# Counting edges as steps, handing expert weights back in blocks, and idle products around the routing, in a GNN and mixture-of-experts kernel

**Profiler page.** How to read it: one execution, slowest core, us unless ns; L and a number is a source line. 1 busy time by engine, 2 the same in 40 slices (tenths; PEclk the granted TensorE clock), 3 DMA queues, 4 the chain that set the end, 5 groups by cost and what they waited for, 6 DMA issues and landing times.

```text
span 602.5 us, 9948 instructions
## 1 busy us (share of the span) xinstructions
PE 533.4 (89%) x3110; PEld 284.4 (47%) x3110; DVE 191.6 (32%) x600; ACT 160.6 (27%) x548; POOL 62.2 (10%) x87
## 2 busy tenths in 40 slices
PE   1867887889999999999799999999998999878883
PEld 1534554634345647544454555555553364334432
DVE  5997778382431020036752010111111011101100
ACT  1667778302111101100221122222222042202210
POOL 3000000012000000000002222221112102112011
PEclk9979999999999999999889999999999999999999
DMA  6159910100201001022679989999999999999990
GB/s 122 14 204 430 427 54 1 35 0 0 79 10 71 0 0 70 0 89 92 220 278 383 424 348 422 419 424 423 425 426 419 418 427 415 419 423 429 418 399 23
DMA packets 25214, 145.79 MB, mean 242 GB/s; under 512 B 10335, under 2 KB 12585, under 8 KB 16738
## 3 DMA queue, kind: packets, MB, share of 16 engines
q1 hardware_dynamic: 21986, 142.91, 58.6%
q0 software_dynamic: 3200, 2.50, 2.0%
HBM read 142.38 MB, written 4.72 MB: 244 GB/s over the span
## 4 chain that ended last, share of the span: by engine, by line
PE 58%; DMA 19%; DVE 8%; ACT 6%; issue 5%; ACTq 2%; POOL 1%; SPq 0%; DVEq 0%; POOLq 0%
DMA w<-in_L_ffn_W 18%; PE P L1033 12%; PE P L977 11%; PE P L858 9%; PE P L868 7%; PE P L877 4%; ACT H L558 3%; ACT H L552 3%; PE P L712 2%; PE P L996 2%; DVE stats L1175 2%; DMA XT<-normed_rows,C 1%; PE P L821 1%; PE P L820 1%; PE P L817 1%
## 5 line engine op out<-in xcount | busy, mean ns | idle before, releaser
L977 PE MATMUL P<-w,H 128*64 128x512 f32 x480 | 109.2, 603 | 13.4 <-DMA w<-in_L_ffn_W 13.4
L1033 PE MATMUL P<-w,FB 128*64 128x256 f32 x1024 | 116.0, 382 | 5.4 <-DMA w<-in_L_ffn_W 5.4
L644 ACT ACTIVATE FB<-P,FB 128x64 f32<-128x64 f32 x256 | 54.2, 360 | 147.2 <-PE P L996 147.2
L1033 PEld LDWEIGHTS P<-w,FB 128*64 128x64 f32 x1024 | 72.0, 137 | 43.7 <-issue 10.6
L1435 DVE COPY H<-P 128x512 f32<-128x512 f32 x32 | 22.1, 692 | 217.0 <-PE P L977 217.0
L712 PE MATMUL P<-H 125*125 125x500 bf16 x176 | 59.6, 416 | 18.5 <-ACT H L558 18.0
L977 PEld LDWEIGHTS P<-w,H 128*64 128x64 f32 x480 | 35.0, 139 | 79.0 <-issue 62.7
L1157 DVE TENSOR_SCALAR H<-iota,small 125x626 bf16<-125x626 f16 x176 | 60.0, 380 | 14.1 <-issue 8.9
L858 PE MATMUL P<-G,XT 128*125 128x512 f32 x120 | 52.0, 593 | 0.0
L712 PEld LDWEIGHTS P<-H 125*125 125x125 bf16 x176 | 25.2, 143 | 44.4 <-ACT H L558 30.9
L868 PE MATMUL P<-C,H 125*128 125x313 f32 (+1 forms) x160 | 42.4, 426 | 0.0
(11 more groups left out here) (297 smaller groups left out, 443.3 us busy)
## 6 DMA issues: line engine op xcount, KB each, us to landing
w<-in_L_ffn_W SPq DMA_DIRECT2D x62, 2048.0 KB, 28.0
G<-in_L_gnn_W SPq DMA_DIRECT2D x3, 1024.0 KB, 5.3
xs<-in_x SPq DMA_DIRECT2D x1, 1120.0 KB
out<-xs SPq DMA_DIRECT2D x5, 224.0 KB
normed_rows<-xn SPq DMA_DIRECT2D x5, 224.0 KB
G<-in_L_ffn_W SPq DMA_DIRECT2D x1, 1024.0 KB, 5.0
C<-in_L_ffn_W SPq DMA_DIRECT2D x1, 1024.0 KB, 5.0
xs<-in_L_ffn_W SPq DMA_DIRECT2D x1, 1024.0 KB, 7.0
```

The source lines that it names most:

```text
L644: g = nc.scalar.activation(hT[:, m, :], P[:, 3 + rd, c * SA:(c + 1) * SA], ACT.Gelu, bias=bT[b][:, m:m + 1])
L977: mm = nc.tensor.matmul(P[g * SA:(g + 1) * SA, h, :], xT[b][:, k, :], w1a[k][:, h, g], start=(k == 0), stop=(k == KD - 1))
L1033: mm = nc.tensor.matmul(P[g * SA:(g + 1) * SA, 7, 0:256], hT[:, m, :], w2_sb[b][:, m, g * 256:(g + 1) * 256], start=False, stop=(m == MH - 1))
```

**Starting point.**

| | before |
|---|---|
| median of 3 runs | 604.44 us (603.6 to 606.24) |
| profiled execution, own time | 604.25 us |
| its span | 602.5 us |
| PE (TensorE) busy | 533.4 us, 89% |
| DVE (VectorE) busy | 191.6 us, 32% |
| ACT (ScalarE) busy | 160.6 us, 27% |
| POOL (GpSimd) busy | 62.2 us, 10% |
| moved by DMA | 145.79 MB |

**Task.**

```python
# graph layers: adjacency with self loops, scaled on both sides
deg = segment_sum(ones, col); dis = rsqrt(deg)
msg = h[row] * (dis[row] * dis[col])[:, None]
agg = segment_sum(msg, col)            # = (scaled count matrix) @ h
...
# expert layer, in full: each token goes to one of E = 16 leaves
for d in range(4):
    logits = xf @ Wr[off:off + cnt].T + br[off:off + cnt]
    leaf = leaf * 2 + (take(logits, leaf) > 0)
onehot = one_hot(leaf, 16)
for w1, bb1, w2, bb2, m in zip(W1, b1, W2, b2, onehot.T):   # w1 512 x 2048, w2 2048 x 512, float32
    h = gelu(xf @ w1 + bb1)
    acc = acc + m[:, None] * (h @ w2 + bb2)
```

**Modification.** It does four things.

- Counting: D is no longer one-hot but a step: column n of an edge is +1 or -1 on either side of its target on ScalarE (one Sign), or 2 and 0 on VectorE (one comparison and a product). The block that is summed up is then a running sum over the targets, with one row more; the product that turns it multiplies by a matrix of halves with both signs (`unstep`) in place of the identity, which takes the differences of neighbouring rows. ScalarE writes three of the four D, VectorE one. The turning now comes with a row of the degrees, so the scaling by the target's degree is done as the block is copied into C, on VectorE.
- Weights: during the first tile W1's blocks are given back one by one, each reloaded with a 1 MB block of expert 3; expert 2's W2 follows in four pieces. The W1 of tile 5 goes into the space that tile 2's W1 has used, a third buffer.
- The last half of the last W2 comes as two transfers with a semaphore each.
- Four `keep_warm` products, whose results nobody reads, around the routing.

The diff, cut:

```diff
-ACT_D = 2
+ACT_D = 3
-FIXED = 3
+FIXED = 4
+        step_at = G[:, 640:640 + NCH * DW // 2].bitcast(F16).rearrange("p (t n) -> p t n", t=NCH)
+        unstep = H[:, 2392:2392 + NC]
...
 # SyncE, after the routing
+            for k in range(KD):
+                if k < KD - 1:
+                    sp.wait_ge(s_w1q, k + 1)
+                else:
+                    sp.wait_ge(s_h, 2)
+                sp.dma_start(w1_sb[0][:, k, :], w1_block(3, k)).then_inc(s_w1[0][k // 2], 16)
+            for q in range(4):
+                h, r = q // 2, q % 2
+                sp.wait_ge(s_l2, q + 1)
+                sp.dma_start(w2_sb[0][:, 4 * q:4 * q + 4, :],
+                             W2[2, h * HID // 2:(h + 1) * HID // 2, :].rearrange("(p m) n -> p m n", p=128)[:, 4 * r:4 * r + 4, :]).then_inc(s_w2[0][h], 16)
             sp.wait_ge(s_table, 1)
...
+            def load_w1_five():
+                e = expert(5)
+                for k in range(KD):
+                    j, r = k // 2, k % 2
+                    half_used(j, 2)
+                    sp.dma_start(w1_two[k], W1[bass.ds(e, 1), j * 256:(j + 1) * 256, :].rearrange("a (p r) n -> p (a r) n", r=2)[:, r, :]).then_inc(s_w1_two, 16)
...
+                    if end and h == 1:
+                        sp.dma_start(w2_sb[b][:, 8:12, :], w[:, 0:4, :]).then_inc(s_w2[b][1], 16)
+                        sp.dma_start(w2_sb[b][:, 12:16, :], w[:, 4:8, :]).then_inc(s_w2_end, 16)
-            load_w1(4, 0, user=0)
-            load_w2(2, 0)
-            load_w1(3, 1, user=1)
+            load_w1(4, 1, user=1)
             load_w2(3, 1)
+            load_w1_five()
             load_w2(4, 0)
-            load_w1(5, 1, user=3)
+            load_w1(6, 0, user=3)
             load_w2(5, 1)
+            load_w1(7, 1, user=4)
+            load_w2(6, 0)
+            load_w2(7, 1)
...
 # ScalarE, per step of the counting
-                    for j in range(ACT_D):
-                        near = nc.scalar.activation(sqd[0:NC, j, :], iota[0:NC, even:even + DW], ACT.Square,
-                                                    bias=ef[0:NC, 1, j, bass.ds(lo_g + u, 1)], scale=-1.0)
-                    near.then_inc(s_near, 1)
-                    act.wait_ge(s_near, base + u + 1)
                     for j in range(ACT_D):
                         act.wait_ge(s_used, (base + u) * RING + j + 1)
-                        nc.scalar.activation(D[0:NC, j, :], sqd[0:NC, j, :], ACT.Relu, bias=ones[0:NC, 0:1], scale=-1.0).then_inc(s_dhot, 1)
+                        nc.scalar.activation(D[0:NC, j, :], step_at[0:NC, t, :], ACT.Sign, bias=ef[0:NC, 1, j, bass.ds(lo_g + u, 1)],
+                                             scale=-1.0).then_inc(s_dhot, 1)
+            def root_degree(t):
+                nc.scalar.activation(disr[t % 2], P[0:NC, 2 * (t % 3) + 1, 128:128 + DW], ACT.Sqrt, bias=ones[0:NC, 0:1]).then_inc(s_sq, 1)
-                nc.scalar.activation(ct[t % 2][:, 0:GROUP], P[0:NC, b0, 0:GROUP], ACT.Copy, scale=dis_c[0:NC, t:t + 1])
+                nc.scalar.activation(ct[t % 2][:, 0:GROUP], P[0:DW, b0, 0:GROUP], ACT.Copy)
...
 # TensorE
             def turn_block(t):
-                    tr = nc.tensor.transpose(P[0:NC, 2 * (t % 3) + m // 4, (m % 4) * NC:(m % 4 + 1) * NC],
-                                             ct[t % 2][:, m * NC:(m + 1) * NC], ident[0:NC, 0:NC])
+                nc.tensor.matmul(P[0:NC, b0 + 1, 0:NC], ct[t % 2][:, 4 * NC:5 * NC], unstep[0:DW, :], start=True, stop=True)
+                deg = ct[t % 2][:, GROUP + LAST - 1:GROUP + LAST]
+                nc.tensor.matmul(P[0:NC, b0 + 1, 128:128 + NC], deg.to_broadcast([DW, NC]), unstep[0:DW, :], start=True, stop=True)
+                nc.tensor.matmul(P[0:NC, b0 + 1, 128 + NC:128 + DW], unstep[0:DW, :], deg, start=True, stop=True).then_inc(s_deg, 1)
+                for m in range(4):
+                    tr = nc.tensor.matmul(P[0:NC, b0, m * NC:(m + 1) * NC], ct[t % 2][:, m * NC:(m + 1) * NC], unstep[0:DW, :], start=True, stop=True)
             count_block(1)
+            turn_block(0)
             transpose_chunk(0, 6)
-            turn_block(0)
             for t in range(2, NCH):
                 count_block(t)
+                turn_block(t - 1)
                 conv_chunk(t - 2, 7, (t - 2) * 128)
                 transpose_chunk(t - 1, 6)
-                turn_block(t - 1)
...
+            keep_warm(1, xn[0:NC, 0, 0:384], bank=0, width=384)
             pe.wait_ge(s_tpc, 2 * NCH + 4)
             logits(7, 0, 4 * NC)
...
             keep_warm(2, xn[0:NC, 0, :], bank=2)
+            keep_warm(1, xn[0:NC, 0, 0:256], bank=2, width=256)
             pe.wait_ge(s_oh, 1)
...
             mm.then_inc(s_xrow, 1)
+            pe.wait_ge(s_w1[1][0], 16)
+            keep_warm(1, w1_sb[1][0:NC, 0, 0:256], bank=2, width=256)
             pe.wait_ge(s_xrowc, 1)
             turn_rows(0)
+            keep_warm(1, w1_sb[1][0:NC, 0, 0:128], bank=2, width=128)
...
 # the first tile: both halves of the hidden layer for each block of W1
+                    if first:
+                        for k in ks:
+                            for h in range(2):
+                                first_a(h, k)
+                        continue
...
 # VectorE
-                            hot = ts(D[0:NC, j, :], iota[0:NC, even:even + DW], ef[0:NC, 1, j, bass.ds(lo_g + u, 1)], None, ALU.is_equal)
+                            hot = ts(D[0:NC, j, :], step_at[0:NC, t, :], ef[0:NC, 1, j, bass.ds(lo_g + u, 1)], 2.0, ALU.is_lt, ALU.mult)
+            def into_c(t):
                 dve.wait_ge(s_sq, t + 1)
-                nc.vector.reciprocal(dis_c[0:NC, t:t + 1], dis_c[0:NC, t:t + 1]).then_inc(s_disc, 1)
+                link(nc.vector.reciprocal(disr[t % 2], disr[t % 2]))
+                nc.vector.tensor_copy(dis_c[0:NC, t:t + 1], disr[t % 2][:, NC:DW])
+                dve.wait_ge(s_turned, t + 1)
+                tt(C[0:NC, 0:4, cols], P[0:NC, b0, 0:4 * NC].rearrange("p (m n) -> p m n", m=4),
+                   disr[t % 2][:, 0:NC].unsqueeze(1).to_broadcast([NC, 4, NC]), ALU.mult)
+                tt(C[0:NC, 4, cols], P[0:NC, b0 + 1, 0:NC], disr[t % 2][:, 0:NC], ALU.mult).then_inc(s_A, 1)
```

More of the change, by code:

```diff
@@ L115, in build @@
         ranges = sb("ranges", [1, 3, NCH], I32)
-        npairs_t = sb("npairs_t", [1, 1], I32)
+        npairs_t = sb("npairs_t", [1, 2], I32)
         home = small[:, 728:744]
@@ L122, in build @@
         x_dram = nc.dram_tensor("normed_rows", [N_NODES, DIM], F32, kind="Internal").ap()
-        sqd = H[:, 1512:1512 + ACT_D * DW // 2].bitcast(BF16).rearrange("p (r n) -> p r n", r=ACT_D)
+        step_i = XT[:, 0:NCH * DW].bitcast(I32)
+        step_at = G[:, 640:640 + NCH * DW // 2].bitcast(F16).rearrange("p (t n) -> p t n", t=NCH)
+        step16 = G[:, 960:960 + DW // 2].bitcast(BF16)
+        unstep = H[:, 2392:2392 + NC]
+        disr = [H[0:NC, 1512 + b * DW:1512 + (b + 1) * DW] for b in range(2)]
         S = H[:, 0:RING * SW // 2].bitcast(BF16).rearrange("p (r n) -> p r n", r=RING)
@@ L140, in build @@
         blin_b = H[:, 640:640 + DIM]
-        ct = [FB[0:NC, b * NPAD:b * NPAD + N_NODES] for b in range(2)]
+        ct = [FB[0:DW, b * 628:b * 628 + GROUP + LAST] for b in range(2)]
         XTn = XT[:, :].rearrange("p (k n) -> p k n", k=KD)
@@ L239, in build @@
         s_er, s_mm, s_ecol, s_mmrow, s_range = (sem(n) for n in ("edge_floats", "group_min_max", "edge_columns", "min_max_rows", "ranges_ready"))
-        s_near, s_dhot, s_go = sem("square_distances"), sem("target_onehot_ready"), sem("group_start")
+        s_dhot, s_stepi, s_unstep = sem("target_steps_ready"), sem("step_places"), sem("unstep_ready")
         s_blk, s_h0s = sem("block_counted"), sem("h0_scaled")
-        s_sq, s_disc, s_ct, s_turned, s_A = (sem(n) for n in
-            ("sqrt_degree_ready", "inverse_ready", "block_scaled", "block_turned", "adjacency_ready"))
+        s_sq, s_deg, s_ct, s_turned, s_A = (sem(n) for n in
+            ("sqrt_degree_ready", "degree_ready", "block_copied", "block_turned", "adjacency_ready"))
         s_agg0, s_agg0c, s_lin, s_x1 = sem("agg0_ready"), sem("agg0_copied"), sem("lin_ready"), sem("x1_ready")
@@ L344, in _, with w1_block @@
             sp.wait_ge(s_gh, NCH * 3)
+            def w1_block(e, k):
+                j, r = k // 2, k % 2
+                return W1[e, j * 256:(j + 1) * 256, :].rearrange("(p r) n -> p r n", r=2)[:, r, :]
             def first_of_two(k):
-                j, r = k // 2, k % 2
-                sp.dma_start(w1_two[k], W1[2, j * 256:(j + 1) * 256, :].rearrange("(p r) n -> p r n", r=2)[:, r, :]).then_inc(s_w1_two, 16)
+                sp.dma_start(w1_two[k], w1_block(2, k)).then_inc(s_w1_two, 16)
             first_of_two(0)
@@ L372, in load_w1, with expert, half_used @@
+            sp.wait_ge(s_table, 1)
+            load_end = sp.value_load(npairs_t[0:1, 1:2], min_val=NE // 2 - 2, max_val=MAX_PAIRS - 2)
+            def expert(i):
```

(121 more changed lines are left out.)

33 lines of the change are left out of this document (9 added, 24 removed).

**Effect.** Run time went down by 2.5%.

The changed kernel takes 589.76 us (589.31 to 591.04) where the kernel before takes 604.53 us: ratio 0.9748, 95% interval 0.9713 to 0.9783, 15.2 us less. The forecast was 591.5 us. The profiled execution took 589.32 us, its span is 587.6 us (602.5 before).

A forecast was written before the change was run, and what follows sets the result against it. VectorE was taken to bound the counting and the expert-weight stream the time after routing. Counting 6.5, first tile 4.5 and end 1.8 us sum to 12.8 us, 604.4 to 591.6 us; predicted 591.5, 8 chances in 10 for 585 to 598 us.

The forecast's parts named there:

- the idle products: Around the routing: they keep the first tile at full clock, about 1 us more on the stream's earlier start.
- a hole of the stream that was valued at nothing: Weight stream after the first tile: taken as full from about 310 us, 412 GB/s later, with no gain forecast there.
- a part of the counting that was valued at half a microsecond: Counting: ScalarE's shorter start saves perhaps 2 us over block boundaries; scaling on VectorE and longer set-up return about 1.5 us.
- the comparison handed over: Counting: one narrow VectorE comparison of 0.16 us goes to ScalarE, period 1.71 to about 1.55 us, some 35 groups, about 6 us.
- the pair on ScalarE: Counting: ScalarE drops its square-then-clip pair; VectorE was taken to bound the counting.
- the step in the first tile: Weight stream at 305 to 310 us, 117 GB/s: giving W1 back block by block starts it earlier, 3.6 us.
- The tail: Kernel's end: halving the last transfer leaves 16 of the 32 products behind it, saving 1.8 us.
- The rival, that pieces of 1 MB slow the stream: Weight stream: twelve pieces run singly at 5.0 us each, 60 us against 30.5, about 626 us; slower had chance 0.03.

**Why the prediction was right, and where its steps were not.**

The forecast was 591.5 us with 585 to 598; 589.76 us was measured. The direction held, and so did the two main places where the time was to be gained, the counting and the stream of weights. That the sum came so near is in part luck: what was too high for the idle products, the first tile and the end stood against a hole of the stream that was valued at nothing, and a part of the counting that was valued at half a microsecond.

**Main cause.** The counting is faster, by more than half of what was gained, and most of the rest comes from a hole in the stream of weights, behind the first tiles, that the change closes. The counting's part alone took the kernel from 604.3 to 595.9 us, 8.3 us by the ratio. All but the four idle products took it on to 589.0 us, 6.9 us more. By the bytes in the traces of these two kernels, some 5 us of the 6.9 are the hole, and 1.3 us the earlier start of the stream in the first tile; the halved last transfer, the third part of it, gave at most 1.4 us. The idle products added nothing (589.0 us without, 589.8 us with them, ratio 0.9748 each).

**The counting: the comparison handed over was sized well, the pair on ScalarE was not.** In each step D, the matrix of the edges' targets, is written four times, and before the change ScalarE wrote two of the four, each as a square and then a clip. The forecast took VectorE's period of 1.71 us for its own load. It valued one narrow comparison handed to ScalarE at 0.16 us in each of some 35 steps, about 6 us, and all else of the counting at half a microsecond (2 us gained, 1.5 us given back). In fact, in the middle blocks ScalarE set the pace. In the trace of the kernel before, a step of it is two squares, a gap, two clips of their results, and a gap (start us, us, engine, line; idle before it and what ended it):

```profile
75.56 0.69 ACT L552 ACTIVATE H<-iota,small 125x126 bf16<-125x126 f16 x2 [0.22 <-ACT H L558]
...
76.37 0.69 ACT L558 ACTIVATE H<-H,ones 125x126 bf16<-125x126 bf16 x2
...
77.28 0.69 ACT L552 ACTIVATE H<-iota,small 125x126 bf16<-125x126 f16 x2 [0.22 <-ACT H L558]
```

0.69 + 0.12 + 0.69 + 0.22 = 1.72 us: the whole period, with nothing in it but ScalarE waiting for its own results. VectorE ran at the same period because it waited for buffers that TensorE freed only after ScalarE's clips:

```profile
76.82 0.42 PE L712 MATMUL P<-H 125*125 125x500 bf16 x1 [0.41 <-ACT H L558]
...
77.08 0.22 PE L713 MATMUL P<-H 125*125 125x127 bf16 x1
77.08 0.25 DVE L1159 TENSOR_SCALAR H<-iota,small 125x126 bf16<-125x126 f16 x1
```

VectorE is done at 77.33 us, TensorE's second product with the first set at 77.30, and VectorE starts the next step at 77.46. With the steps written by ScalarE in one operation, but two of four D still on VectorE as before, VectorE repeated after 1.50 us in the three middle blocks: its own load was 0.2 us shorter than the step. With three on ScalarE it repeats after 1.34 to 1.43 us. So a step of these blocks lost some 0.33 us, 0.22 us of it with the pair and 0.11 us with the comparison.

Not every step gained by the pair. In the first two blocks of the kernel before, VectorE ran ahead of ScalarE for some steps and repeated after 1.50 us there too. In the last block it took 1.66 to 1.68 us a step with its old load even without the pair; the runs do not show why. Over the whole counting, read at the first product of the aggregation behind it, the start is at 112.67 us before, at 108.87 us with two D for each engine but no pair, and at 102.36 us after the change (102.3 to 103.2 us in six traces with the change's counting). So 6.5 us come with the third D for ScalarE, near the forecast's 6 us, though by less than its 0.16 us in the steps of the middle blocks and by more in those of the last. All else, the broken pair among it, gave 3.8 us, where half a microsecond was forecast. The 6.5 us were measured with the pair gone; the third D without that was not tried. Of the 10.3 us together 1.6 us were lost behind the counting in that profile, and the kernel with the counting alone gained 8.3 us.

The Trainium skill (ScalarE: Activation LUTs, What ACT_TABLE_LOAD costs) says that activations behind each other overlap by about 93 ns. The trace agrees: one takes 0.39 us, two 0.69 us and three 0.98 us. The gap of 0.12 us between squares and clips shows that a pair in which one reads the other's result has no such overlap here.

**The stream of weights: the step in the first tile was sized too high, and a second hole was missed.** The forecast gave 3.6 us to W1's return by blocks in the first tile, as if the whole stretch at 117 GB/s were filled. The first transfer does go out earlier, 3.1 us into the tile where the kernel with the counting alone has it at 5.5 us. The first 15 us of the tile in that kernel, and then in the change without the idle products (length, busy us of PE, PEld, DVE, ACT, POOL, granted clock, DMA share, GB/s):

```profile
292.95:297.95 5.00, 5.00 (x16) 1.90 (x18) 4.12 (x21) 0.00 (x0) 1.25 (x1) 0.66 0.46 189
297.95:302.95 5.00, 5.00 (x27) 1.95 (x24) 1.89 (x6) 0.59 (x3) 0.00 (x0) 1.00 0.73 249
302.95:307.95 5.00, 5.00 (x84) 3.82 (x88) 2.41 (x9) 2.80 (x14) 0.00 (x0) 1.00 0.99 423
```

```profile
291.81:296.81 5.00, 5.00 (x16) 1.92 (x18) 4.12 (x21) 0.00 (x0) 1.25 (x1) 0.66 0.69 237
296.81:301.81 5.00, 5.00 (x27) 1.94 (x24) 1.88 (x6) 0.59 (x3) 0.00 (x0) 1.00 1.02 377
301.81:306.81 5.00, 5.00 (x84) 3.82 (x88) 2.41 (x9) 2.79 (x14) 0.00 (x0) 1.00 0.90 360
```

5 x (237 + 377 + 360 - 189 - 249 - 423) / 424 = 1.3 us of the stream. Given back only at the end of the first tile's first product, with all else of the change, W1 cost 4.6 to 5.2 us (594.3 us); but that is later than the kernel before gave it back, which did so in halves, so this loss is not what the blocks gain.

The forecast held the stream to be full from about 310 us on and gave the third W1 buffer nothing. But the kernel before moves only 208 GB/s from 350 to 355 us, 2.5 us idle, and with the counting alone the hole was 4.9 us long (210 and 226 GB/s from 340 to 350 us). The change has none (419, 444 and 405 GB/s from 340 to 355 us), nor has it with W1 given back whole and the third buffer kept. When the third buffer's load was held back until tile 3 had used its own W1, a hole of 10.7 us of idle opened and the kernel took 599.0 us, 9.2 us more; that hole is larger since the late load held up other transfers as well. What the forecast said of the stream, that what is gained there carries through to the end because transfers set it, is what these runs show. The shares of 5 and 1.3 us are read from the bytes; no run has the third buffer alone.

The Trainium skill (Perfetto Trace Analysis, Optimization Strategy) says that a gap which repeats on the engine that should be saturated can mean that there is no space for the next tile, as by too few buffers. The trace agrees in part: the gap did not repeat, it was one hole of 208 GB/s in a stream of 423, and it was gone with a third buffer.

**The idle products: the step failed.** About 1 us was forecast because they would keep the first tile at full clock. In the changed kernel's profile the first tile's first product does take 6.9 us instead of 8.8 us. But in four further profiles with them it took 8.6, 9.2, 8.6 and 8.6 us, against 8.8 us in the three without them. And leaving them out changed no time that can be measured.

**The tail: mis-sized.** Halving the last transfer was to save 1.8 us. TensorE now ends 2.4 us behind the last landing instead of 3.8 us, so the halving gave at most 1.4 us; and the chain's last wait for weights is for the second half of W1, at 567.25 us, with 12.5 us of TensorE's work behind it. This was read from the two traces only; the halving was not undone by itself.

**The rival, that pieces of 1 MB slow the stream, did not come.** They landed after 8 to 10 us (medians of the page) instead of 5.0 us, but several at a time: where those of the third buffer are under way, from 335 to 355 us, the stream moves 382 to 444 GB/s.

**What to carry to other kernels.**

Where several engines run at one period, look for the one whose period adds up without anybody else: here two pairs of operations and the engine's own waits made 1.72 us, while the engine with the most work in the step had 0.2 us to spare. Then add up the second longest period too, since it is what remains when the first is broken: here that was VectorE's 1.50 us, and handing it less work then gave more of the counting's gain (6.5 us) than all the rest of the change there (3.8 us). When a stream of transfers sets the end, add up its idle stretches over the whole stream, the short ones behind the first tiles too, since those made here were paid nearly in full (4.6 us or more for 5.4 us of idle, 9.2 us for 10.7 us). Where issues run in order, a wait for one buffer also holds up the transfers behind it. An idle product is worth keeping only if the time shows it, and one profile at full clock does not.

**What the runs showed of the hardware that was not expected.**

TensorE's clock fell in one stretch in some runs and not in others, with the same products ahead of it. In the changed kernel the first 20 products of the small network took 7.17 us instead of 5.53 us. Stretches of 2 us of the kernel after, the first of them just ahead of these products, and then those of the kernel before at the same place (columns as above):

```profile
121.52:123.52 2.00, 0.70 (x5) 0.36 (x5) 1.64 (x8) 0.00 (x0) 0.00 (x0) 0.99 0.00 0
123.52:125.52 2.00, 2.00 (x4) 1.44 (x5) 0.47 (x1) 0.00 (x0) 1.97 (x1) 0.50 0.00 0
125.52:127.52 2.00, 2.00 (x6) 1.29 (x6) 0.48 (x2) 0.43 (x1) 2.00 (x1) 0.66 0.00 0
127.52:129.52 2.00, 2.00 (x10) 1.41 (x9) 0.86 (x3) 0.86 (x2) 1.62 (x1) 1.00 0.00 0
```

```profile
131.84:133.84 2.00, 0.70 (x5) 0.36 (x5) 1.64 (x8) 0.00 (x0) 0.00 (x0) 1.00 0.00 0
133.84:135.84 2.00, 2.00 (x8) 1.49 (x9) 0.60 (x2) 0.43 (x1) 1.97 (x1) 1.00 0.00 0
135.84:137.84 2.00, 2.00 (x9) 1.47 (x8) 0.86 (x3) 0.86 (x2) 2.00 (x1) 1.00 0.00 0
```

In both, TensorE works for 0.70 us of the 2 us just ahead. After the change the granted clock then stands at 0.50 and 0.66, at or near the lower of its two levels, 1.2 of 2.4 GHz, for some 3 to 4 us; before the change it stays at 1.00. The same 20 products were slow in two of the eight traces, those of the changed kernel (7.17 us) and of the counting alone (7.11 us), and took 5.53 us in the other six, all with 0.70 us of work in the 2 us ahead. So that work does not tell alone whether the clock falls. And of five traces with the idle products the first tile's product was fast in one. What decides it wasn't tested.
